# The second product of every second unit in a dense mixture, from f32 to three f16 passes

### What is the reference?

```python
def _L0_ffn_ref(x, centroids, W1, b1, W2, b2):     # E=8, TOP_K=2, D=128, DFF=512
    u = x.reshape(b * s, d)
    gates = jax.nn.sigmoid(u @ centroids.T)
    ...                                            # top 2 of 8, normalised
    h = jax.nn.gelu(jnp.einsum('nd,edf->enf', u, W1) + b1[:, None, :], approximate=False)
    outs = jnp.einsum('enf,efd->end', h, W2) + b2[:, None, :]
    out = jnp.einsum('ne,end->nd', gates, outs)
    return out.reshape(b, s, d)

x = L0_attn_x
x = x + 0.5 * _L0_ffn_ref(_layernorm(x), ...)      # first call
x = x + _L0_attn_ref(_layernorm(x), ...)
x = x + 0.5 * _L0_ffn_ref(_layernorm(x), ...)      # second call
...                                                # L1_ffn, L1_attn, L1_ffn
```

### What does the change do?

In experts 0 to 5, the units of odd number (12 of 32 in each call) take their second product in three f16 passes. ScalarE copies the Gelu's result to f16 (the upper half) after the Gelu, GpSimd subtracts that from the f32 result to f16 (the lower half), once per 512 tokens, and TensorE multiplies the halves with f16 halves of the second weights. These are made by GpSimd in the first call from a longer raw load, and take the place of the f32 columns in the slot; the host orders the second weights' blocks 1, 3, 0, 2 for that. Two buffers each hold the upper and lower halves of a unit.

```diff
--- before.py
+++ after.py
@@ -55,6 +55,7 @@
 GROUPS = 4
 HG = H // GROUPS
 ARENA = 30 * 1024
+HALVED_EXPERTS = 6
 
 
 PACK = [[(0, 0)], [(1, 0), (7, 896)], [(2, 0), (6, 768)], [(3, 0), (5, 640)], [(4, 0)]]
@@ -221,8 +222,16 @@
             return record(**out)
 
         HB = 3
-        ff = carve([("h", HB * TOK, F32), ("wf", 2 * DFF, F32),
-                    ("u2", TOK, F32), ("hT", TOK, F32), ("t0", DFF, F32), ("t1", DFF, F32)])
+        WCUT = DFF + FC // 2 * D
+        HALVED = [n_ for n_ in range(FC * HALVED_EXPERTS) if n_ % 2]
+
+        def cut_at(e):
+            return WCUT if e < HALVED_EXPERTS else DFF
+
+        ff = carve([("h", HB * TOK, F32), ("wf", 2 * WCUT, F32),
+                    ("u2", TOK, F32), ("hT", TOK, F32), ("t0", DFF, F32), ("t1", DFF, F32),
+                    ("hH", 2 * TOK, F16), ("hL", 2 * TOK, F16)])
+        fH, fL = (v.rearrange("p (s n) -> p s n", s=2) for v in (ff.hH, ff.hL))
         u2 = ff.u2.rearrange("p (t d) -> p t d", t=T)
         wf = ff.wf.rearrange("p (s n) -> p s n", s=2)
         fh = ff.h.rearrange("p (s n) -> p s n", s=HB)
@@ -366,37 +375,39 @@
         bsem = sems("bias", "w gT gTs b2 xb")
 
         def ffn_sems(k):
-            names = "h1 act y x"
+            names = "h1 act y x hi lo"
             bias = dict(gT=bsem.gT, gTs=bsem.gTs, b2=bsem.b2, xb=bsem.xb, c0=NCH * k)
             return sems(f"f{k}", names, **bias)
 
         wload = [sem(f"wload{j}") for j in range(WSLOTS)]
         wraw = [sem(f"wraw{j}") for j in range(2)]
-        split = sems("split", "hi lo")
+        split = sems("split", "hi lo hi2 lo2")
 
         def slot_hi(e):
-            return ws[:, e % WSLOTS, 0:DFF // 2].bitcast(F16)
+            return ws[:, e % WSLOTS, 0:cut_at(e) // 2].bitcast(F16)
 
         def slot_lo(e):
-            return ws[:, e % WSLOTS, DFF // 2:DFF].bitcast(F16)
+            return ws[:, e % WSLOTS, cut_at(e) // 2:cut_at(e)].bitcast(F16)
 
         def slot_out(e):
-            return ws[:, e % WSLOTS, DFF:2 * DFF]
+            return ws[:, e % WSLOTS, cut_at(e):2 * DFF]
 
         def load_expert(sp, f, e):
 
             if e >= 2:
                 sp.wait_ge(split.lo, e - 1)
-            sp.dma_start(wf[:, e % 2, :], a["W"][e][:, 0:DFF]).then_inc(wraw[e % 2], 16)
+                sp.wait_ge(split.lo2, min(e - 1, HALVED_EXPERTS))
+            sp.dma_start(wf[:, e % 2, 0:cut_at(e)], a["W"][e][:, 0:cut_at(e)]).then_inc(wraw[e % 2], 16)
             if e >= WSLOTS:
                 sp.wait_ge(f.y, NCH * FC * (e - WSLOTS + 1))
                 sp.wait_ge(kept_sem[e % WSLOTS], 16)
-            sp.dma_start(slot_out(e), a["W"][e][:, DFF:]).then_inc(wload[e % WSLOTS], 16)
+            sp.dma_start(slot_out(e), a["W"][e][:, cut_at(e):]).then_inc(wload[e % WSLOTS], 16)
 
         def keep_expert(sp, e):
 
             sp.wait_ge(*loaded(0, e))
             sp.wait_ge(split.lo, e + 1)
+            sp.wait_ge(split.lo2, min(e + 1, HALVED_EXPERTS))
             sp.dma_start(kept[e], ws[:, e % WSLOTS, :]).then_inc(kept_sem[e % WSLOTS], 16)
 
         def load_kept(sp, fs, e):
@@ -412,16 +423,40 @@
         def loaded(call, e):
             return wload[e % WSLOTS], 16 * (E0 // WSLOTS * call + e // WSLOTS + 1)
 
-        def split_gpsimd(pool, f):
-
-            for e in range(E0):
-                pool.wait_ge(wraw[e % 2], 16 * (e // 2 + 1))
-                if e >= WSLOTS:
-                    pool.wait_ge(f.y, NCH * FC * (e - WSLOTS + 1))
-                    pool.wait_ge(kept_sem[e % WSLOTS], 16)
-                nc.gpsimd.tensor_copy(slot_hi(e), wf[:, e % 2, :]).then_inc(split.hi, 1)
-                pool.wait_ge(split.hi, e + 1)
-                nc.gpsimd.tensor_tensor(slot_lo(e), wf[:, e % 2, :], slot_hi(e), ALU.subtract).then_inc(split.lo, 1)
+        def split_first(pool, f, e):
+
+            pool.wait_ge(wraw[e % 2], 16 * (e // 2 + 1))
+            if e >= WSLOTS:
+                pool.wait_ge(f.y, NCH * FC * (e - WSLOTS + 1))
+                pool.wait_ge(kept_sem[e % WSLOTS], 16)
+            hi, lo = slot_hi(e)[:, 0:DFF], slot_lo(e)[:, 0:DFF]
+            nc.gpsimd.tensor_copy(hi, wf[:, e % 2, 0:DFF]).then_inc(split.hi, 1)
+            pool.wait_ge(split.hi, e + 1)
+            nc.gpsimd.tensor_tensor(lo, wf[:, e % 2, 0:DFF], hi, ALU.subtract).then_inc(split.lo, 1)
+
+        def split_second(pool, e):
+
+            hi, lo = slot_hi(e)[:, DFF:], slot_lo(e)[:, DFF:]
+            nc.gpsimd.tensor_copy(hi, wf[:, e % 2, DFF:WCUT]).then_inc(split.hi2, 1)
+            pool.wait_ge(split.hi2, e + 1)
+            nc.gpsimd.tensor_tensor(lo, wf[:, e % 2, DFF:WCUT], hi, ALU.subtract).then_inc(split.lo2, 1)
+
+        def halve_unit(pool, f, n):
+
+            i = HALVED.index(n)
+            pool.wait_ge(f.hi, i + 1)
+            for c in range(NCH):
+                r = EVERY.columns(c)
+                nc.gpsimd.tensor_tensor(fL[:, i % 2, r], fh[:, n % HB, r], fH[:, i % 2, r],
+                                        ALU.subtract).then_inc(f.lo, 1)
+
+        def halve_scalar(act, f, n):
+
+            i = HALVED.index(n)
+            act.wait_ge(f.act, n + 1)
+            if i >= 2:
+                act.wait_ge(f.y, NCH * (HALVED[i - 2] + 1))
+            nc.scalar.activation(fH[:, i % 2, :], fh[:, n % HB, :], ACT.Copy).then_inc(f.hi, 1)
 
         def ffn_gpsimd(pool):
 
@@ -459,21 +494,33 @@
             def outputs(n):
 
                 e, q = divmod(n, FC)
-                _, wo = weights(e)
+                (wh, wl), wo = weights(e)
                 if ne == E1 and n == FC:
                     pe.wait_ge(ptb.w, 4)
+                halved = ne == E0 and n in HALVED
                 w = slice(q * D, (q + 1) * D)
+                if ne == E0 and e < HALVED_EXPERTS:
+                    w = slice(DFF + q // 2 * D, DFF + (q // 2 + 1) * D) if halved else slice(q // 2 * D, (q // 2 + 1) * D)
                 for c in range(tk.chunks):
-                    if c == 0:
+                    if halved:
+                        pe.wait_ge(f.lo, NCH * HALVED.index(n) + c + 1)
+                        if c == 0:
+                            pe.wait_ge(split.lo2, e + 1)
+                    elif c == 0:
                         pe.wait_ge(f.act, n + 1)
                     if q == 0 and e > 0 and tk.chunks == NCH:
                         pe.wait_ge(f.x, NCH * (e - 1) + c + 1)
                     b = out_bank(e, c, tk)
                     for t in range(tk.per_chunk):
                         r = slice((c * tk.per_chunk + t) * P, (c * tk.per_chunk + t + 1) * P)
-                        m = nc.tensor.matmul(b[:, t * D:(t + 1) * D], fh[:, n % HB, r], wo[:, w],
-                                             start=q == 0 and t == 0, stop=q == FC - 1 and t == tk.per_chunk - 1,
-                                             skip_group_check=True)
+                        first, past = q == 0 and t == 0, q == FC - 1 and t == tk.per_chunk - 1
+                        if halved:
+                            h = HALVED.index(n) % 2
+                            m = three(pe, b[:, t * D:(t + 1) * D], (fH[:, h, r], fL[:, h, r]),
+                                      (wh[:, w], wl[:, w]), False, past, skip=True)
+                        else:
+                            m = nc.tensor.matmul(b[:, t * D:(t + 1) * D], fh[:, n % HB, r], wo[:, w],
+                                                 start=first, stop=past, skip_group_check=True)
                     m.then_inc(f.y, 1)
 
             units = ne * FC
@@ -508,6 +555,8 @@
                 pre = hidden_bank(n, tk)
                 dst = fh[:, n % HB, 0:tk.tiles * P].rearrange("p (c n) -> p c n", c=tk.chunks)
                 nc.scalar.activation(dst, pre, func, bias=bias).then_inc(f.act, 1)
+                if ne == E0 and n in HALVED:
+                    halve_scalar(act, f, n)
                 if 2 <= n < 2 + len(gate):
                     gate[n - 2]()
                 weighted_bias(n)
@@ -2018,13 +2067,24 @@
             nc.gpsimd.memset(v0[:, :, :, DH0:32], 0.0).then_inc(const.vone, 1)
             pool.wait_ge(const.vone, 1)
             nc.gpsimd.memset(v0[:, :, :, DH0:DH0 + 1], 1.0).then_inc(const.vone, 1)
-            split_gpsimd(pool, moe[0].f)
+            split_first(pool, moe[0].f, 0)
+            split_first(pool, moe[0].f, 1)
+            split_second(pool, 0)
+            split_second(pool, 1)
+            for e in range(HALVED_EXPERTS):
+                halve_unit(pool, moe[0].f, FC * e + 1)
+                split_first(pool, moe[0].f, e + 2)
+                halve_unit(pool, moe[0].f, FC * e + 3)
+                if e + 2 < HALVED_EXPERTS:
+                    split_second(pool, e + 2)
             split_weights(pool)
             clean_gpsimd(pool)
             scale_gpsimd(pool)
 
             pool.wait_ge(*done[1])
             attn0_gpsimd(pool, tn0)
+            for n_ in HALVED:
+                halve_unit(pool, moe[1].f, n_)
             ffn_gpsimd(pool)
```

(4 more changed lines are left out.)

### Where does the old version spend its time?

One profiled execution on the slowest core, in us unless ns is written; L12 is line 12 of the kernel. 1 busy time (PEld: TensorE's weight loads), 2 busy tenths in 40 slices (PEclk: granted clock), 3 DMA queues, 4 the chain that ended last, 5 costly groups with the idle time before them and its releaser, 6 DMA issues.

```text
span 575.3 us, 10288 instructions; the slowest of 8 cores (566.6 to 575.3 us)
## 1 busy us (share of the span) xinstructions
PE 506.0 (88%) x4056; PEld 323.6 (56%) x4056; DVE 350.8 (61%) x978; ACT 298.9 (52%) x437; POOL 126.5 (22%) x177
## 2 busy tenths in 40 slices
PE   5999999988777887888979999999989976869886
PEld 2687878774322232333346877787648732546755
DVE  5745565566787787863075567552462467688553
ACT  0556556631457566657616656563146032747825
POOL 5211152000002222212100000008731133447300
PEclk8699999998998799988898999999979877879998
DMA  8822221111000000000000111100040004022000
GB/s 163 249 80 74 75 93 38 38 36 38 0 2 1 1 1 3 1 2 1 1 0 2 38 38 38 36 2 10 10 92 2 1 5 105 2 55 58 3 1 9
DMA packets 12226, 20.21 MB, mean 35 GB/s; under 512 B 3209, under 2 KB 5906, under 8 KB 12050
## 3 DMA queue, kind: packets, MB, share of 16 engines
q1 hardware_dynamic: 12178, 19.55, 12.5%
HBM read 12.04 MB, written 4.33 MB: 28 GB/s over the span
## 4 chain that ended last, share of the span: by engine, by line
PE 71%; DVE 15%; ACT 9%; issue 3%; DMA 1%; ACTq 0%; DVEq 0%
PE psum L474 23%; PE psum L286 8%; PE psum L287 8%; PE psum L288 7%; PE psum L890 6%; ACT arena L998 4%; PE psum L845 3%; DVE mx L1820 2%; PE psum L870 2%; DVE mx L1063 2%; DVE u L329 1%; DVE x L541 1%; PE psum L344 1%; PE psum L601 1%; PE psum L876 1%
## 5 line engine op out<-in xcount | busy, mean ns | idle before, releaser
L474 PE MATMUL psum<-ws,arena 128*128 128x128 f32 x1024 | 128.3, 280 | 0.4 <-DVE x L541 0.2
L474 PEld LDWEIGHTS psum<-ws,arena 128*128 128x128 f32 x1024 | 123.4, 194 | 6.9 <-issue 1.8
L510 ACT ACTIVATE arena<-psum,b 128x1024 f32<-128x1024 f32 (+1 forms) x80 | 83.4, 1046 | 67.3 <-PE psum L288 67.1
L1063 DVE TENSOR_REDUCE mx<-psum 128x8 f32<-128x1024 f32 x72 | 85.5, 1221 | 21.8 <-PE psum L870 16.5
L998 ACT ACTIVATE arena<-psum 128x1024 f32<-128x1024 f32 x72 | 71.4, 1025 | 34.5 <-PE psum L845 34.2
L541 DVE SCALAR_TENSOR_TENSOR x<-psum,gw,x 128x128 f32<-128x128 f32 x144 | 39.1, 343 | 39.9 <-PE psum L474 39.5
L1040 POOL TENSOR_SCALAR_AFFINE_SELECT arena<-arena 128x256 f32<-128x256 f32 x64 | 26.0, 406 | 168.9 <-ACT arena L998 168.9
L287 PE MATMUL psum<-uH,ws 128*128 128x512 f16 x128 | 50.8, 397 | 0.0
L286 PE MATMUL psum<-uH,ws 128*128 128x512 f16 x128 | 50.7, 396 | 0.0
L288 PE MATMUL psum<-uL,ws 128*128 128x512 f16 x128 | 50.5, 395 | 0.0
L890 PE MATMUL psum<-arena 128*32 128x384 f32 (+3 forms) x480 | 42.3, 464 | 0.0
(11 more groups left out here) (301 smaller groups left out, 945.0 us busy)
## 6 DMA issues: line engine op xcount, KB each, us to landing
kept<-ws SPq DMA_DIRECT2D x8, 512.0 KB, 4.5
ws<-kept SPq DMA_DIRECT2D x8, 512.0 KB, 3.2
arena<-arena SPq DMA_DIRECT2D x24, 128.0 KB, 2.3
arena<-in_W SPq DMA_DIRECT2D x8, 256.0 KB, 5.7
ws<-in_W SPq DMA_DIRECT2D x8, 256.0 KB, 5.3
arena<-in_PJ SPq DMA_DIRECT2D x2, 512.0 KB, 6.0
x<-in_x SPq DMA_DIRECT2D x1, 512.0 KB, 3.9
arena<-mrow SPq DMA_DIRECT2D x20, 2.0 KB
```

The lines of the kernel that those rows point to most:

```text
L474: m = nc.tensor.matmul(b[:, t * D:(t + 1) * D], fh[:, n % HB, r], wo[:, w], start=q == 0 and t == 0, stop=q == FC - 1 and t == tk.per_chun ...
L510: nc.scalar.activation(dst, pre, func, bias=bias).then_inc(f.act, 1)
L1063: nc.vector.reduce_max(mx0[:, b % 2, :, at:at + 3 * step + 1:step], o_.rearrange("p (j s n) -> p j s n", j=2, n=P), AX_X).then_inc(n.mxd, 1)
```

### What were the times without the change?

| what | value |
|---|---|
| time, median of 3 runs | 577.55 us (576.47 to 577.55) |
| time of the profiled execution | 576.99 us |
| its span on the slowest core (core 3) | 575.3 us |
| spans of the 8 cores | 566.6 to 575.3 us |
| mean granted TensorE clock, core 3 | 0.922 |
| TensorE (PE) busy | 506.0 us, 88% |
| TensorE weight loads (PEld) busy | 323.6 us, 56% |
| VectorE (DVE) busy | 350.8 us, 61% |
| ScalarE (ACT) busy | 298.9 us, 52% |
| GpSimd (POOL) busy | 126.5 us, 22% |
| chain that ended last | PE 71%, of it line 474 (second product) 23%, lines 286 to 288 (f16 passes) 23% |

### What happened to the run time?

Run time went down by 1.2%.

The changed kernel takes 571.21 us (median of 4 runs, 569.2 to 600.46), the kernel before 577.55 us beside it. The ratio is 0.9877 with a 95% interval of 0.9835 to 0.9918, so about 0.9877 x 577.55 = 570.4 us; an execution in which the cores of one die ran longer at a lower clock, as that of 600.46 us, is left out of every ratio here. The profiled execution took 570.38 us, its slowest core (core 2) has a span of 568.7 us.

The account below looks back on a forecast made before the run. The prediction took TensorE to set the pace in the dense calls: 577.55 us less 24 x 0.45 = 10.8 us, plus about 1 us of waits, gives about 567.8 us; it forecast 567.5 us, range 564.5 to 572.

Parts of the forecast that it names:

- the 1.34 us: Second product of a changed unit: 24 f16 matmuls take 1.34 us, as in the attention's value projection, against 1.79 before.
- the helpers keep up: Dense calls: ScalarE's copy and GpSimd's subtraction finish in time, with 2.6 us spare and small waits in a few units.
- 3.4 us out of 6.0: Between a unit's first and second product: Gelu, copy and first subtraction need 3.4 us of 6.0 available.
- The feared case: Dense calls: search steps and copies queue on ScalarE, each halved unit 1 us late, about 590.5 us; chance of slower 0.07.
- the term of 1 us for waits: Dense calls: small waits in a few units, about 1 us lost in all.
- 0.45 us from each block: Second products of the 24 changed units: each block 0.45 us shorter, 1.79 to 1.34 us.
- 10.8: Both dense calls: total gain of 24 units at 0.45 us each, 10.8 us.
- the other stages stay as they are: Everything outside the changed dense calls: no change in time.
- the 9.8 us that were summed: Whole kernel: the 10.8 us gain less about 1 us lost to waits.

### Why was the prediction right, and where it missed?

**The main cause: shorter TensorE blocks.** The kernel became faster because 24 second products on a TensorE that was busy for 39.88 of 40 us went from 1.78 to 1.89 us each to 1.34. The two dense calls, from the first second product to the last ones, fell from 100.79 and 96.09 us to 97.53 and 92.16, 7.19 us together. With the eight f32 matmuls put back and every copy and subtraction kept, the 24 blocks took 43.78 us together, without them 32.18, so 0.48 us less a block, and the calls took 11.53 us longer (104.15 and 97.07 us). That this is so near to the blocks' 11.6 us is chance: other losses, 4.3 us there and 4.4 here, happen to be alike. The prediction took the 1.34 us from another stage of the kernel before, where 24 f16 matmuls of 128x128 with a new weight each stand in a row; the new blocks measured 1.34 us. The granted clock was 1.00 from 40 to 80 us and from 345 to 385 us, one stretch of each call, before and after, so it has no part in these blocks. The Trainium skill, FP8 and Floating Point Precision, section TensorE Precision Notes, says that a true f32 product is four passes through the array. An estimate from that figure is 0.75 x 1.79 = 1.34 us for three passes of four; the trace agrees.

**Right: the helpers keep up.** The prediction gave ScalarE's copy and GpSimd's subtraction 3.4 us out of 6.0. The copy measured 1.06 us, the subtraction 1.16, and the f16 blocks ran for 1.34 us with no odd unit held back by more than 0.15 us. The feared case, every halved unit 1 us late and 590.5 us, did not occur. But the helpers are not free: with the f32 matmuls put back beside them, the calls took 4.3 us longer than in the kernel before. Waits that GpSimd's work caused by holding VectorE up are 2.7 us of it, and 1.6 us came from a granted clock of 0.50 behind the longest of them.

**Missed: the term of 1 us for waits.** The sum took 0.45 us from each block and gave 1 us back for small waits. With its own 0.45 us the waits should have been 3.6 us in the calls, and they arise on VectorE, which the prediction left out. A total of the threshold search on TensorE starts a step on VectorE (four small operations and two counts, about 2 us); only then does VectorE sum up an expert, and only when half of that sum is done may TensorE start the next expert's second product. From total to that product it took 3.59 to 3.74 us before, with the f32 block hiding nearly all of it. At five of the 24 places the shortened block lies inside this chain. There the stretches from total to product sum up to 18.32 us before (3.74, 3.59, 3.59, 3.74, 3.66) and 19.64 after (3.60, 3.67, 4.34, 3.59, 4.44). The prediction's 0.45 us each would have made 18.32 - 5 x 0.45 = 16.07, so 3.57 us are missing, and 10.8 - 3.57 = 7.2 us is what the calls gave (7.19). With VectorE's counts cut to 16 of 512 columns at these places in both kernels, the change gave 10.56 us in the calls: the missing part lies there. That 10.8 less 3.57 comes out so exactly is partly luck: measured block by block the 24 got 11.6 us shorter, 0.48 each, and the added waits are 4.4 us, 3.9 of them between block and product at the five places. The sum had both too small, the waits by far the more.

**How the 3.6 us divide.** With GpSimd's new subtractions left out of the changed kernel, the five stretches took 3.59, 3.58, 3.59, 3.59 and 3.66 us, 18.01 together. So 18.01 - 16.07 = 1.9 us is the chain as such, which a shorter block can't shorten, and 19.64 - 18.01 = 1.6 us is GpSimd, which held VectorE's small operations up. The shares hold for this arrangement alone: with the f32 matmuls put back, where the chain by itself was nearly hidden, GpSimd's holds cost 2.7 us and the lower clock behind one of them 1.6. One such place of the changed kernel, timeline of core 2:

```profile
99.47 0.28 PE L1314 MATMUL psum<-cnt,ones 128*128 128x4 f32 x2
...
99.48 1.05 POOL L836 CAST qkH<-arena 128x1024 f16<-128x1024 f32 x1
...
99.99 0.55 DVE L1249 SCALAR_TENSOR_TENSOR high<-below,high 128x4 f32<-128x4 f32 x1
...
100.61 0.67 POOL L839 TENSOR_TENSOR l0L<-l0f,l0H 128x256 f16<-128x256 f32 x1
...
100.78 0.53 DVE L1270 TENSOR_SCALAR edge<-cand 128x2 f32<-128x2 f32 x1
...
102.55 2.15 DVE L590 SCALAR_TENSOR_TENSOR x<-psum,gw,x 128x128 f32<-128x128 f32 x8
...
103.81 2.10 PE L522 MATMUL psum<-ws,arena 128*128 128x128 f32 x16 [1.40 <-DVE x L590]
```

The GpSimd work seen here is not the new subtraction but the weights' preparation for the attention, which now comes behind the subtractions in GpSimd's order and so fell on a search step. In the kernel before it stood elsewhere, and the same two operations took 0.16 and 0.17 us at this place.

**Missed: "the other stages stay as they are".** The first product of the first call starts 1.6 us later: at 20.69 to 21.06 us (means over eight cores) in the changed kernel and four variants of it, which all split the second weights too, at 19.06 to 19.24 us in the kernel before and two variants that don't. About 0.8 us of it is the first normalisation on VectorE (from its first statistics to its first result 6.28 to 6.67 us against 5.54 to 5.70), beside a GpSimd that now splits more; about 0.4 us is a later arrival of x beside longer weight loads. The rest was not taken apart, nor was the start tried by itself.

**Variation between executions.** In the profiled executions the spans of the cores fell by 7.25 us on average, and not by the 5.6 that calls and start make. The attention between the calls was 0.5 us longer, and from the end of the second call to the end of the kernel the profile after is 2.1 us shorter (160.7 against 162.7 us, means of the cores). That last part goes with the granted clock, and not with the kernel: in all eight kernels measured here, cores with a mean clock of 0.882 in that stretch took 163.9 to 164.8 us for it, cores with 0.911 took 159.8 to 160.5. Before, four of the eight cores had 0.882 there, after, one. Whether these 2 us are also in the 7.1 us that the ratio of the runs (0.9877) gives is not shown; without them the time would have been about 571.9 us, barely inside the range.

**The outcome.** 571.21 us (about 570.4 by the ratio) against 567.5 forecast: faster as said, within 564.5 to 572, by about 7.1 of the 9.8 us that were summed.

### What carries over to other kernels?

When a block on the busiest engine gets shorter, look at what starts beside the block and must end before the next one: a chain on another engine that was just hidden can become the limit, and the blocks inside it then give little or nothing back, as at five of 24 places here. Count the blocks that stand in front of such a wait and leave them out of the sum. And work put on an idle GpSimd had two prices beside its own time here: small VectorE operations that met it lasted until it ended (2.06 us instead of 0.17 in one case), and what stood behind it in GpSimd's order moved to another place.

### What did the runs show of the hardware?

With the f32 matmuls put back and the helpers kept, a VectorE operation on 128x4 f32 took 2.06 us instead of 0.17 when a GpSimd subtraction of 2.13 us had begun 0.09 us before it, and both ended within 0.02 us of each other (107.80 and 107.82 us). In the first dense call of the changed kernel the means of three such operations of the search rose from 292 to 432 ns, 189 to 367 and 192 to 338, while VectorE's counts with an accumulator (740 and 738 ns), its sum out of PSUM (343 and 342) and its comparison with a PSUM operand (162 and 163) kept theirs. The Trainium skill, SBUF — State Buffer, section Who interferes with whom, says that VectorE and GpSimd share a pair of ports that one holds for a whole instruction, that VectorE needs it for two inputs in SBUF or for a plain tensor_scalar in a two-port mode, and not in the form that writes its accumulator. The trace agrees, with these numbers. How long the held operation took went by GpSimd's instruction and not by its own four elements, and that was not in the sum.

A wait of TensorE was also followed by a lower clock. With the f32 matmuls put back it idled for 2.14 us in front of the product at 110.54 us (core 4), and its granted clock was 1.00 until 111.8 us, 0.50 until 115.2 and then 1.00 again; the work from this product to the next took 4.98 us instead of 3.37, on all eight cores alike.
